# Token network with its output weights stationary and the result turned back by TensorE

### Which function is being tuned?

```python
def _L0_ffn_ref(x, attention_mask, wr, br, w1, b1, w2, b2):
    ...
    h = jax.nn.gelu(jnp.einsum('bkd,dh->bkh', sel, w1) + b1)
    y = jnp.einsum('bkh,hd->bkd', h, w2) + b2
    w_sel = jnp.take_along_axis(weights, sel_idx, axis=1)
    y = y * w_sel[..., None]
    batch_idx = jnp.arange(b)[:, None]
    processed = jnp.zeros_like(x).at[batch_idx, sel_idx].set(y)
    return processed + x
```

### What does the change do?

The second product has its operands exchanged: a slice of the output weights is the stationary operand and the hidden values are streamed, in groups of 512 and 384 tokens, so that the result has channels on partitions. ScalarE adds the bias, now one value per partition, while it copies the result from PSUM into `yT`; TensorE then turns the seven tiles back, and VectorE reads them from PSUM as before. The row of ones and its products are gone. The first product takes the same groups of 512 and 384 tokens in place of 448 and 448. Group 0 of the new result has a PSUM tensor of its own, group 1 uses the first buffer of the first product. In TensorE's order the new second product follows the first at once, then come the transposes of the next input, those of the quantised tile, and last the transposes back. The bias is loaded with one channel on each partition.

```diff
-        b2 = sb("b2", [1, C])
-        ones = sb("ones", [1, P])
+        b2 = sb("b2", [P, 1])
...
-        hT = [sb(f"hT{h}", [P, 4, 448]) for h in range(2)]
+        hT = [sb(f"hT{h}", [P, 4, 512 - P * h]) for h in range(2)]
+        yT = [sb(f"yT{h}", [P, 512 - P * h]) for h in range(2)]
...
+        p_o0 = ps("p_o0", [P, 512])
+        p_o = [p_o0[:, :], p_h[0][:, 0:3 * P]]
...
-                                 (b1[:, :], d["f_b1"]), (b2[:, :], d["f_b2"])):
+                                 (b1[:, :], d["f_b1"]), (b2[:, :], d["f_b2"].rearrange("o c -> c o"))):
...
                         for n in range(8):
                             h, m = n // 4, n % 4
-                            p.wait("tT", 0, 2)
+                            a, b = groups[h]
+                            p.wait("tT", 0, 2, h + 1)
                             if n < 2:
                                 p.wait("hT", -1, 8, 7 + n)
                             else:
                                 p.wait("hT", 0, 8, n - 1)
-                            nc.tensor.matmul(p_h[n % 2][:, 0:448], w1[:, P * m:P * (m + 1)], tT[s][:, 448 * h:448 * h + 448],
+                            if n == 0:
+                                p.wait("yT", -1, 2)
+                            nc.tensor.matmul(p_h[n % 2][:, 0:P * (b - a)], w1[:, P * m:P * (m + 1)], tT[s][:, P * a:P * b],
                                              start=True, stop=True).then_inc(S["hp"], 1)
+                        for g, (a, b) in enumerate(groups):
+                            p.wait("hT", 0, 8, 4 * g + 4)
+                            p.wait("yT", -1, 2, g + 1)
+                            for m in range(4):
+                                mm = nc.tensor.matmul(p_o[g], w2[:, m, :], hT[g][:, m, :], start=m == 0, stop=m == 3)
+                            mm.then_inc(S["op"], 1)
...
-                    if p.has(0):
-                        for g, (a, b) in enumerate(groups):
-                            p.wait("x2", -1, 2, g + 1)
-                            for j in range(a, b):
-
-                                p.wait("hT", 0, 8, 4 if (j + 1) * P <= 448 else 8)
-                                for m in range(4):
-                                    lo, hi = j * P, (j + 1) * P
-                                    for h in range(2):
-                                        x, y = max(lo, 448 * h), min(hi, 448 * h + 448)
-                                        if x < y and hi - lo == y - x:
-                                            nc.tensor.matmul(p_y[g][:, j - a, :], hT[h][:, m, x - 448 * h:y - 448 * h], w2[:, m, :],
-                                                             start=m == 0, stop=False)
-                                        elif x < y:
-                                            nc.tensor.matmul(p_y[g][x - lo:y - lo, j - a, :], hT[h][:, m, x - 448 * h:y - 448 * h], w2[:, m, :],
-                                                             start=m == 0, stop=False)
-                                mm = nc.tensor.matmul(p_y[g][:, j - a, :], ones[:, :], b2[:, :], start=False, stop=True)
-                            mm.then_inc(S["yp"], 1)
                     if p.has(-1):
...
                         mm.then_inc(S["qp"], 1)
+                    if p.has(0):
+                        for g, (a, b) in enumerate(groups):
+                            p.wait("yT", 0, 2, g + 1)
+                            p.wait("x2", -1, 2, g + 1)
+                            for j in range(a, b):
+                                mm = nc.tensor.transpose(p_y[g][:, j - a, :], yT[g][:, P * (j - a):P * (j - a + 1)], ident[:, :])
+                            mm.then_inc(S["yp"], 1)
...
                             if n % 4 == 0:
-                                p.wait("yp", -1, 2, h + 1)
-                            nc.scalar.activation(hT[h][:, m, :], p_h[n % 2][:, 0:448], ACT.Gelu_apprx_tanh, bias=b1[:, m:m + 1]).then_inc(S["hT"], 1)
+                                p.wait("op", -1, 2, h + 1)
+                            nc.scalar.activation(hT[h][:, m, :], p_h[n % 2][:, 0:512 - P * h], ACT.Gelu_apprx_tanh, bias=b1[:, m:m + 1]).then_inc(S["hT"], 1)
+                        for g in range(2):
+                            p.wait("op", 0, 2, g + 1)
+                            p.wait("yp", -1, 2, g + 1)
+                            nc.scalar.activation(yT[g][:, :], p_o[g], ACT.Identity, bias=b2[:, 0:1]).then_inc(S["yT"], 1)
...
-                nc.vector.memset(ones[:, :], 1.0)
```

More of the change, by code:

```diff
@@ L1004, in routed_ffn @@
         p_q = ps("p_q", [P, 1024], BF16)
+        p_o0 = ps("p_o0", [P, 512])
+        p_o = [p_o0[:, :], p_h[0][:, 0:3 * P]]
         S = {n: ctx.enter_context(nc.semaphore("ff_" + n)) for n in (
-            "consts_in", "ready", "x_in0", "x_in1", "x_out0", "x_out1", "t1", "t12", "trp", "tT", "hp", "hT", "yp",
+            "consts_in", "ready", "x_in0", "x_in1", "x_out0", "x_out1", "t1", "t12", "trp", "tT", "hp", "hT", "op", "yT", "yp",
             "x2", "stat", "ve", "rstd", "xq", "xi", "qp", "pix", "passed")}
```

### What does the profiler show before the change?

How to read it: one execution, slowest core, us unless ns; L and a number is a source line. 1 busy time by engine, 2 the same in 40 slices (tenths; PEclk the granted TensorE clock), 3 DMA queues, 4 the chain that set the end, 5 groups by cost and what they waited for, 6 DMA issues and landing times. The chain is left out here.

```text
span 11890.1 us, 134931 instructions
## 1 busy us (share of the span) xinstructions
PE 5229.5 (44%) x32541; PEld 3456.9 (29%) x32541; DVE 5988.9 (50%) x19017; ACT 3463.3 (29%) x8040; POOL 6210.2 (52%) x6287
## 2 busy tenths in 40 slices
PE   0113888888775999776323222232322222222000
PEld 0113666666664666554101111110111011011000
DVE  9997999998986555553212121111212121111588
ACT  0002555555552333333212111111212121111233
POOL 0001444444441111366777777777777777777676
PEclk9756888888886999887666666666666666666555
DMA  0001111111112111354222222222222222222365
GB/s 20 0 0 43 29 32 29 30 31 29 32 29 74 47 47 48 91 139 111 45 41 47 42 42 45 42 47 38 49 40 44 42 45 44 39 48 40 129 229 217
DMA packets 1329633, 658.98 MB, mean 55 GB/s; under 512 B 1058560, under 2 KB 1246574, under 8 KB 1324654
## 3 DMA queue, kind: packets, MB, share of 16 engines
q1 hardware_dynamic: 1146286, 576.49, 17.8%
q0 software_dynamic: 183104, 80.22, 6.3%
HBM read 344.86 MB, written 313.71 MB: 55 GB/s over the span
## 5 line engine op out<-in xcount | busy, mean ns | idle before, releaser
L1832 POOL DMA_INDIRECT gr_rec<-rec,gr_idx x4096 | 3973.3, 970 | 1545.1 <-issue 1209.3
L1857 PE MATMUL gr_p_h<-gr_tT,gr_w 128*128 128x512 f32 x1568 | 842.5, 692 | 3988.1 <-ACT gr_hT L1891 3956.1
L1976 DVE TENSOR_SCALAR gr_pen<-gr_same 128x64 f32<-128x64 f32 x64 | 12.5, 195 | 3478.2 <-DMA gr_rec<-rec,gr_idx 3478.2
L1857 PEld LDWEIGHTS gr_p_h<-gr_tT,gr_w 128*128 128x128 f32 x1568 | 345.7, 225 | 4466.6 <-ACT gr_hT L1891 4041.3
L549 POOL TENSOR_TENSOR at_sq<-at_qk 128x256 f32<-128x256 f32 x392 | 265.8, 678 | 2330.5 <-ACT at_qk L591 2329.3
L1904 ACT ACTIVATE gr_ee<-gr_dd 128x512 f32<-128x512 f32 x64 | 40.3, 629 | 3910.3 <-DVE gr_dd L1995 3910.3
L1862 PE MATMUL gr_p_y<-gr_hT,gr_w 128*128 128x512 f32 x1568 | 688.9, 592 | 0.0
L1956 DVE STREAM_TRANSPOSE gr_z<-gr_yb 128x2048 f32<-128x2048 f32 x98 | 226.5, 2311 | 890.0 <-ACT gr_yb L1896 857.8
L2131 POOL DMA_INDIRECT cb_a<-scan,cb_idx x392 | 521.3, 1330 | 141.6 <-issue 113.4
L1891 ACT ACTIVATE gr_hT<-gr_p_h,gr_b 128x512 f32<-128x512 f32 x784 | 517.7, 688 | 184.7 <-PE gr_p_h L1857 181.4
L1342 POOL DMA_INDIRECT adst<-co_rec,co_idx x448 | 423.1, 944 | 223.1 <-issue 142.6
(11 more groups left out here) (366 smaller groups left out, 14195.6 us busy)
## 6 DMA issues: line engine op xcount, KB each, us to landing
y<-gr_z SPq DMA_DIRECT2D x392, 256.0 KB, 5.2
cb_y<-y SPq DMA_DIRECT2D x28, 3584.0 KB, 12.8
gr_rec<-rec,gr_idx POOLq DMA_INDIRECT x4096, 2.4
scan<-gr_out SPq DMA_DIRECT2D x64, 768.0 KB, 3.5
at_xs<-in_x_win SPq DMA_DIRECT2D x56, 448.0 KB, 3.8
x<-at_x SPq DMA_DIRECT2D x56, 448.0 KB, 4.2
ff_x<-x SPq DMA_DIRECT2D x56, 448.0 KB, 3.3
x<-ff_x SPq DMA_DIRECT2D x784, 32.0 KB
```

Source lines behind the costliest of these rows:

```text
L1832: nc.gpsimd.indirect_dma_start(out=rec[s][:, j, :], out_offset=None, in_=rec_dram, in_offset=bass.IndirectOffsetOnAxis(ap=idx[s][:, j:j + ...
L1857: nc.tensor.matmul(p_h[m % 4][:, :], w1[:, P * m:P * (m + 1)], tT[b.k][:, :], start=True, stop=True).then_inc(S["hp"], 1)
```

### What were the times without the change?

| | |
|---|---|
| median of 3 runs | 11898.37 us (11893.16 to 11900.04) |
| profiled execution | 11891.95 us, span 11890.1 us |
| mean granted TensorE clock over the span | 0.715 |
| stage of the token network, first to last product of the second weights | 3801 us to 4868 us |
| busy over the whole span | PE 44%, DVE 50%, ACT 29%, POOL 52% |

### Faster or slower?

The kernel now needs 1.7% less time.

| | before | after |
|---|---|---|
| median | 11891.19 us (8 runs, 11874.20 to 11900.04) | 11687.39 us (8 runs, 11675.73 to 11700.76) |
| ratio | | 0.983, 95% interval 0.982 to 0.9841 |
| span of the profiled execution | 11890.1 us | 11684.6 us |
| quantised tiles of the token network, from the first to the last (55 strips) | 1055.0 us, 19.18 us a strip | 816.3 us, 14.84 us a strip |
| graph stage, from its first to its last gather | 5516.5 us | 5555.1 us |

The kernel became 204 us (1.7%) faster, more than the 168 us forecast, and ends 8 us under the range. The last two rows of the table are the parts that matter: the token network gained 4.34 us on each of 56 strips, 243 us, and the graph stage, which the change does not touch, became 39 us longer.

The account below looks back on a forecast made before the run. TensorE was taken to bound the token network: 0.77 + 7.0 + 0.41 + 0.77 + 7.3 = 16.25 us a strip, 3.1 us less, 174 us over 56 strips, taken as 168 us; 11,730 us, range 11,695 to 11,785.

Parts of the forecast that it names:

- the 168 us forecast: Whole kernel: 174 us less over 56 token-network strips, taken as 168 us for filling, draining and the scattered bias load.
- That TensorE sets the pace and keeps its clock: Token network: TensorE is the limit, busy for 171.7 of 180 us at a granted clock of 1.00.
- The rival of a lost clock: Token network: longer streams lower TensorE's clock, strip 20.3 us, kernel 11,951 us; slower in all 0.02, no chance of its own.
- The new second product, forecast at 7.0 us: Token-network strip: eight products of 512 and 384 columns take about 7.0 us in place of 10.34 us.
- The first product, forecast at 7.3 us: Token-network strip: same columns, 7.0 us, plus 0.3 us kept of its wait for ScalarE, against 7.84 us before.
- the wait of 0.94 us: First product before: wait for ScalarE's pixel copies; most should go as these run under the transposes back, 0.3 us kept.
- the strip of before that was read in the timeline, 19.36 us: One steady token-network strip before: 0.77 us, 10.34 us, 0.41 us and 7.84 us of TensorE pieces.
- their sum had 174 us: Token network: a new strip of 16.25 us, 3.1 us less, makes 174 us over 56 strips.
- The small terms: Token-network strip: seven added transposes back at 0.77 us, transposes of the quantised tiles at 0.41 us.
- ScalarE's two new passes: Token-network strip: at most 0.69 us each, hidden under the second group's products and two sets of transposes.
- VectorE was no limit: Token network: VectorE had the quantised tile ready 8.4 us before TensorE took it, so 3 us less leaves it no limit.

### Why was the prediction right in its direction and too small?

The forecast was 11,730 us, with a range from 11,695 to 11,785 us; the kernel took 11,687 us.

**The main cause.** The gain comes from the token network, where TensorE sets the pace: 4.34 us on each of 56 strips, 243 us. By far the largest part is that the seven one-row bias products of each strip are gone. With these products alone taken out of the kernel before, the strip fell from 19.18 to 15.40 us and the kernel became 220 us faster (ratio 0.9812), no less than with the whole change (0.983). The visible idea of the change, to hold the output weights and stream 512 and 384 tokens, gained nothing by itself: with the transposes back it takes 6.79 us a strip, and the old form without bias rows 6.58 us. With the new form, but the quantised tile still turned last as before, the strip takes 15.54 us, 0.14 us more than with the bias rows alone gone. The other part of the gain is the new order of the transposes, which brings the strip from 15.54 to 14.84 us. What the new layout was good for is that ScalarE can add the bias there, as one value per partition.

**That TensorE sets the pace and keeps its clock** was right: before it was busy for 171.7 of 180 us, after for 499.8 of 500 us, at the granted clock of 1.00 both times. The rival of a lost clock did not come.

**The new second product, forecast at 7.0 us, took 6.02 us.** This is the step that failed. Its rate was carried over from the first product (twelve records in 5.33 us, which is 5.18 us from the first start to the start of the next piece), with the reading that this was what TensorE needs for those columns. It was not: the first product has two PSUM buffers, and each of its products waits until ScalarE has applied the GELU to the product two places before it. With a third buffer in the changed kernel, and nothing else, it fell from 6.89 to 6.02 us a strip and the kernel gained 254 us instead of 204. The second product waits for nobody between its products, so it takes 0.43 us for a record of 512 columns, the time that the first product took for one of 448. The trace of before showed this where the forecast did not look: the weight loads of the first product waited for ScalarE for 212.8 us in all, the products themselves for only 45.4 us; with the third buffer the loads waited for 0.2 us. Error: 0.98 us a strip, 55 us in all.

**The first product, forecast at 7.3 us, took 6.89 us.** The forecast put it at 7.0 us and left 0.3 us of the wait of 0.94 us that it had behind ScalarE's pixel copies. Nothing of that wait was left: without it the first product had taken 7.84 - 0.94 = 6.90 us before. That the order of the transposes hides the pixel copies was right: with the quantised tile turned last again, the wait came back (0.62 us in the strip looked at), the strip took 15.54 us, and the kernel gained 174 us instead of 204. Error of size: 0.41 us a strip, 23 us. Against both errors, 78 us, the strip of before that was read in the timeline, 19.36 us, was 0.18 us above the mean of 19.18 us, 10 us in all; so the strips gave 243 us where their sum had 174 us.

**The small terms** were right: transposes back 0.77 us as forecast, those of the quantised tile 0.39 us for 0.41. ScalarE's two new passes stayed hidden (TensorE has no idle time ahead of the transposes back), and VectorE was no limit: with a third buffer, in strips of 13.90 us, TensorE was busy for 500.0 of 500 us.

**What the forecast left out: 39 us given back in the graph stage.** By the strips alone the kernel would have gained 243 us. The stage of the gathers, far behind the change, grew from 5516.5 to 5555.1 us. GpSimd's gathers and the gaps of 0.30 us between them make up 5182.6 of the 5516.5 us, and in every second round a gather now starts 0.11 us behind an addition of VectorE instead of together with it, and is held until after its end (1.40 us instead of 0.94), and a later one runs into a longer part of a multiplication (2.84 us instead of 2.30). The trigger is the change's two new semaphores: the kernel before with two semaphores that nothing uses became 44 us slower, with 5557.7 us in that stage, while putting VectorE's removed memset back into the changed kernel, or taking it out of the kernel before together with the bias rows, did not bring this about (5560.7 us and 5511.5 us). How two semaphores shift the gathers by 0.11 us stays open. So it is partly luck that the forecast came as near as it did: this loss, which it did not know of, hid 39 us of its error on the strips, and without it the kernel would have ended near 11,648 us, 47 us under the lower bound and not 8.

The Trainium skill, in "SBUF — State Buffer", section "SBUF: two separate sides", has the rule that VectorE with two SBUF inputs and a GpSimd operation that reads SBUF take a shared port pair as an exclusive lock, and that whichever starts first blocks the other. The section does not say whether an indirect DMA counts as such an operation; this one has its index tile among its inputs. If it does, the gather that starts 0.11 us late must wait, and the trace agrees for the gathers that start behind VectorE. It does not show the other half of the rule: the multiplication took 2.70 to 2.71 us in all 64 rounds, also where a gather had started 0.12 us before it. The same page measures the end of the block at about 115 ns after VectorE's end, for another operation; here the gathers end 0.72 to 0.73 us after it, with the rest of their own work in it.

### What carries over to other kernels?

Before a rate is carried from one product to another, look at what its weight loads wait for: a stream of products that shows no idle time can still be paced by the engine that empties its PSUM buffers, and one more buffer then shortens it (50 us here, where longer rows by themselves gained nothing). A bias that is added by a one-row product costs more than its records: take it out alone first to see what a new layout really brings. And a gain of a few tens of us should be looked for stage by stage, since a loop of 4096 gathers on GpSimd changed its length by some 40 us here through two semaphores elsewhere.

### What did the runs show of the hardware that was not expected?

- A product with one row of weights cost 0.54 us of TensorE's time, measured by taking it out (0.41 us for its own records, the rest in the products beside it); a full one of 128 rows took 0.23 us once the bias rows were gone. Its weight load was nearly as long as a full one, from the view of the tile in the kernel before (ns min/median/max, first and last start):

```profile
L1071 PEld LDWEIGHTS ff_p_y<-ff_w,ff_hT x2688: 186/192/193, 3801.2 to 4867.8; 128*128 128x128 f32 x192
...
L1076 PEld LDWEIGHTS ff_p_y<-ff_b,ff_ones x784: 180/182/185, 3802.3 to 4868.2; 1*128 1x128 f32 x196
```

  The Trainium skill, "TensorE: Matmul & The Clock Gate", section "LDWEIGHTS (loading the stationary operand)", says that a load's time goes by its columns and not by the rows of the contraction; the trace agrees (182 ns for 1 row, 192 ns for 128). Why the products beside a bias row slow down as well (1.08 to 1.09 us for four, against 0.92 us) was not settled.
- Reloading 128x128 float32 weights for every 128 columns was no handicap: 24 such products and the eight half ones of tile 3 took 6.58 us, the eight products of 512 and 384 columns that did the same work 6.02 us, and 0.77 us more to turn the result.
- Two PSUM buffers with one ScalarE pass per product held eight products to 6.89 us, three buffers to 6.02 us, at the granted clock of 1.00 in both; the wait stood on the weight loads (187.4 us and 0.2 us in the stage) and not on the products.
- Two more semaphores, cleared by GpSimd ahead of its loop, made the graph stage 41 us longer (5516.5 to 5557.7 us).
